# Graph network kernel: the 350-wide one-hot reads a 32-bit iota instead of a 16-bit one

**Profile.** The page is one execution under the profiler, slowest core; times in us unless marked ns, Lnnn a source line. Parts: engine busy times, 40 slices in busy tenths (PEclk is TensorE's granted clock), DMA queues, the critical chain, the costliest instruction groups (busy, mean ns, idle before and its releaser), DMA issues.

```text
span 598.1 us, 14425 instructions
## 1 busy us (share of the span) xinstructions
PE 489.5 (82%) x4288; PEld 396.4 (66%) x4288; DVE 409.7 (69%) x1711; ACT 327.5 (55%) x814; POOL 406.0 (68%) x423
## 2 busy tenths in 40 slices
PE   1399999896897798999769789798989879879970
PEld 0167776684675585787658577586768768668870
DVE  5696867676686588679767658579776767664144
ACT  1376666555565457557655545556665655454125
POOL 6777777777777777777777777677777777770000
PEclk9999999567566868589966887789997999799995
DMA  7523323332323323333332332233332323220003
GB/s 253 142 75 87 86 79 85 80 89 78 89 69 83 86 73 84 87 83 94 80 82 71 82 84 71 71 86 86 83 88 76 85 77 81 76 80 6 2 13 96
DMA packets 74336, 49.05 MB, mean 82 GB/s; under 512 B 53463, under 2 KB 67213, under 8 KB 74125
## 3 DMA queue, kind: packets, MB, share of 16 engines
q0 software_dynamic: 13312, 27.29, 16.3%
q1 hardware_dynamic: 60941, 20.77, 14.0%
HBM read 36.18 MB, written 1.60 MB: 63 GB/s over the span
## 4 chain that ended last, share of the span: by engine, by line
PE 42%; POOL 19%; issue 14%; DVE 12%; DMA 4%; ACT 4%; SPq 4%; DVEq 1%; ACTq 0%
POOL work L775 19%; PE ps L809 11%; PE ps L831 11%; PE ps L846 8%; PE ps L635 3%; PE ps L821 3%; DVE work L908 3%; SPq L769 2%; PE ps L566 2%; ACT AT L964 2%; PE ps L586 2%; DVE work L898 1%; DMA xb<-in_x 1%; DVE work L940 1%; DMA bases<-in_first 1%
## 5 line engine op out<-in xcount | busy, mean ns | idle before, releaser
L775 POOL DMA_INDIRECT work<-in_x,idx x336 | 327.6, 975 | 107.5 <-issue 99.4
L964 ACT CAST AT<-ps 128x350 f32 x416 | 196.8, 473 | 94.8 <-PE ps L849 51.0
L846 PE MATMUL ps<-work 128*128 128x350 f16 x416 | 141.5, 384 | 16.2 <-ACT AT L964 9.6
L908 DVE TENSOR_SCALAR work<-work 128x350 f16<-128x350 f16 x416 | 113.6, 322 | 36.3 <-PE ps L846 30.6
L831 PE MATMUL ps<-work 128*128 128x39 f32 x672 | 114.5, 329 | 28.9 <-issue 28.9
L831 PEld LDWEIGHTS ps<-work 128*128 128x128 f32 x672 | 106.9, 242 | 38.2 <-issue 32.6
L809 PE MATMUL ps<-AT 128*128 128x128 bf16 (+1 forms) x1575 | 112.3, 231 | 0.0
L809 PEld LDWEIGHTS ps<-AT 128*128 128x128 f16 (+1 forms) x1575 | 102.5, 105 | 0.8
L846 PEld LDWEIGHTS ps<-work 128*128 128x128 f16 x416 | 57.0, 137 | 56.7 <-ACT AT L964 29.9
L775 POOL DMA_INDIRECT AT<-in_x,idx x80 | 77.4, 968 | 24.4 <-issue 23.8
L849 PE MATMUL ps<-work 128*128 128x25 f16 x416 | 87.5, 212 | 0.0
(11 more groups left out here) (118 smaller groups left out, 495.1 us busy)
## 6 DMA issues: line engine op xcount, KB each, us to landing
work<-work SPq DMA_DIRECT2D x312, 32.0 KB
work<-in_x,idx POOLq DMA_INDIRECT x336
work<-in_efT SPq DMA_DIRECT2D x52, 64.0 KB
hT<-in_xT SPq DMA_DIRECT2D x1, 1600.0 KB, 10.8
xb<-in_x SPq DMA_DIRECT2D x25, 64.0 KB, 2.2
out<-work SPq DMA_DIRECT2D x6, 256.0 KB
AT<-in_x,idx POOLq DMA_INDIRECT x80
AT<-in_rows SPq DMA_DIRECT2D x1, 512.0 KB, 3.9
```

What stands on the lines that cost most here:

```text
L775: pool.indirect_dma_start(gathered_tile(u, j), None, x, bass.IndirectOffsetOnAxis(idx[:, t:t + 1], 0))\
L846: nc.tensor.matmul(psA[j % 2], own[j], mv[:, j, :], start=True, stop=False, skip_group_check=True).then_inc(mv_used, 1)
L908: nc.vector.tensor_scalar(mv[:, j, :], iota[:, 0:CCOLS], m_key[:, t:t + 1], None, ALU.is_equal).then_inc(mv_done, 1)
L964: nc.scalar.copy(AT[:, :, bass.ds(base[j], CWIN)], psA[j % 2].rearrange("p (a w) -> p a w", w=CWIN)).then_inc(copied, 1)
```

**Timings so far.**

- median of 3 runs: 595.52 us (595.24 to 598.22)
- the profiled execution, its own time: 600.03 us
- span of the profiled execution: 598.1 us
- TensorE busy: 489.5 us (82%)
- VectorE busy: 409.7 us (69%)
- GpSimd busy: 406.0 us (68%)
- ScalarE busy: 327.5 us (55%)
- mean granted TensorE clock: 0.843

**Task.**

```python
# layer 0
e = (edge_feat @ We1 + be1) @ We2 + be2
msg = relu(e + node_feat[src])
pooled = segment_sum(msg, dst, num_segments=3125)
h = (1.0 + eps) * node_feat + pooled
h = relu(bn(h @ Wm1 + bm1)) @ Wm2 + bm2
x = layernorm(x + bn(h))
# layer 1
out1 = x @ W1.T + b1
aggr = segment_sum(x[src], dst, num_segments=3125)
x = layernorm(x + out1 + aggr @ W2.T + b2)
```

**Modification.** A second iota of the same 350 numbers, `iota_w`, is held in 32-bit floats, and the 350-wide comparison reads it; its output stays 16-bit. The tile takes 1,400 bytes of each partition, and the scratch for dynamic DMAs is set to 8,192 bytes (the line before had no such setting). GpSimd fills the new tile at the start, and three wait counts move up by one.

```diff
+        iota_w = sb("iota_w", [P, CCOLS])
...
-                dve.wait_ge(pool_consts, 4)
+                dve.wait_ge(pool_consts, 5)
...
-                    nc.vector.tensor_scalar(mv[:, j, :], iota[:, 0:CCOLS], m_key[:, t:t + 1],
+                    nc.vector.tensor_scalar(mv[:, j, :], iota_w[:, :], m_key[:, t:t + 1],
                                             None, ALU.is_equal).then_inc(mv_done, 1)
...
+            nc.gpsimd.iota(iota_w[:, :], [[1, CCOLS]], base=0, channel_multiplier=0,
+                           allow_small_or_imprecise_dtypes=True).then_inc(pool_consts, 1)
             nc.gpsimd.memset(ident[:, :], 0.0).then_inc(pool_consts, 1)
-            pool.wait_ge(pool_consts, 2)
+            pool.wait_ge(pool_consts, 3)
...
-            dve.wait_ge(pool_consts, 3)
+            dve.wait_ge(pool_consts, 4)
...
-    nc = bacc.Bacc("TRN2", target_bir_lowering=False, num_devices=1)
+    nc = bacc.Bacc("TRN2", target_bir_lowering=False, num_devices=1, dynamic_dma_scratch_size=8192)
```

**Estimate beforehand.** Three chains were taken to share the main loop: TensorE (42%), GpSimd's gathers (19%), VectorE (12%). VectorE's 5 us plus 1 to 3 us for gathers, less perhaps 2 us for buffers, gave about +5 us: 600.5 us, range 594 to 611.

**Effect.** The kernel now needs 2.0% more time.

The changed kernel takes 607.47 us (median of 4 runs, 607.26 to 609.40) against 595.80 us for the kernel before (4 runs, 595.24 to 598.22). The ratio is 1.0195, with a 95% interval of 1.016 to 1.023: slower by 11.7 us.

The account below looks back on a forecast made before the run.

Parts of the forecast that it names:

- The comparison's own cost: 350-wide one-hot on VectorE: reading 32-bit adds 91 ns to each comparison, to about 413 ns.
- The gathers: GpSimd's gathers in the main loop: longer VectorE comparisons hold them longer, adding 1 to 3 us.
- VectorE's chain: Main loop: VectorE's 12% of the chain holds this line for 20 us, some 60 comparisons, adding 5 us.
- the forecast way: Whole kernel: slower, about +5 us; chance 0.60 for slower by over 0.5%.
- Buffers that take something back: Main loop: buffers ahead take back perhaps 2 us of the added time.
- Scratch and second iota: Smaller scratch for dynamic DMAs and the second iota: taken as free.
- The way to a faster kernel: Gathers lose their excess over 940 ns, held up less by 32-bit reading: about 591 us; faster by over 0.5%: chance 0.09.

**Why the prediction missed.**

**The main cause.** The change made the kernel slower, by 11.7 us (595.80 to 607.47 us), because the longer comparison holds up GpSimd's gathers, which pace the loop. The gathers' excess over 940 ns, summed over 416 of them, rose from 13.9 to 23.3 us, and the mean of those that meet all four comparisons of a group from 1095 to 1356 ns. With the iota laid out as 25 rows of 14 16-bit numbers the comparison was nearly as long (386 against 401 ns median) but held no gather up (of the 21 that met four of them, none took more than 949 ns), and the kernel took 598.66 us beside 598.19 us for the kernel before: no measurable loss.

**The comparison's own cost: right.** The prediction expected 91 ns more, to 413 ns (its rounded terms, 0.5 less 0.23 ns an element, would give 95). The mean rose from 322 to 407 ns, and where the comparisons stand back to back the distance from start to start rose from 223 to 313 ns.

**The gathers: right mechanism, a term far too small. This is the step that made the sum miss.** The prediction allowed 1 to 3 us for gathers held up by VectorE, since it took them to pace only part of the loop, and gave no other working. Their excess grew by 9.4 us. Two things were missing in the term. First, four comparisons follow without a break, so a hold grows by up to four times 90 ns: from 0.98 to 1.34 us for the run of four. A memset ahead of each comparison broke the runs up, the longest gather fell from 1729 to 1144 ns, and the ratio to the kernel before from 1.0195 to 1.0030.

Second, GpSimd had little slack. In the trace of before it issues 416 gathers at 973 ns with 305 ns between most of them, from 3.4 to 537.7 us. It waited 7.2 us, 11 times, for buffers to come free, and only 3.8 us of that is over the usual 305 ns. Such an engine paces the loop, though it stood for only 19% of the chain of waits that ended last. The sum can be followed in two profiled executions, of the changed kernel (607.46 us) and of the same kernel with the 16-bit iota read again (597.28 us, 1.8 us below its median): the gathers together take 10.9 us longer, the pauses between them 2.1 us less, and the last gather starts at 543.3 instead of 534.6 us, some 8.7 us later. The spans are 605.6 and 595.4 us, so 8.7 of the 10.2 us are there before the last gather starts. What makes the other 1.5 us stays open.

**VectorE's chain: the main term, and the runs don't bear it out.** The prediction took VectorE's 12% of the chain, gave this line its part by busy time, 20 us or some 60 comparisons, and made 5 us of it. The chain's own list has the line at 2.5%, which is 15 us. With the same added length in the layout of 25 rows of 14 the kernel lost 0.15% (between -0.2 and +0.5%, so -1 to +3 us). Its gathers also had 3.2 us less excess than those of before, which may hide a cost of about that size, so VectorE's own part isn't shown to be nothing; it is not what made the change slow. VectorE had waits to fill: its idle time ahead of these comparisons fell from 36.3 to 19.6 us in the changed kernel. And its share of the chain followed no loss: it was 16% in the run with 25 rows of 14 and 21% in the changed kernel with memsets, at 1.0015 and 1.0030 of the time of before. A share of the chain says where it ran in one execution, not that more work there moves the end. That the time moved the forecast way rests in good part on this term, and so partly on luck.

**Buffers that take something back: right in size.** The prediction took off 2 us. The pauses of GpSimd beyond the usual 305 ns were 3.8 us before and none in the changed kernel; against the kernel with the 16-bit iota read again they took back 2.1 us.

**Scratch and second iota: nearly right.** They were taken as free. With the 16-bit iota read again the ratio is 1.0046 (1.0011 to 1.0082), so they may cost 0.6 to 5 us; the gathers don't show it (excess 12.4 us), and which of the parts it is stays open.

**The way to a faster kernel** was that reading 32-bit makes VectorE hold GpSimd up less, which would have given about 591 us. It held GpSimd up for longer. The width of the values isn't the cause: with 16-bit values at every other element, where the comparison took 398 ns, gathers went up to 1672 ns and the time to 606.81 us beside 599.10 us.

By the Trainium skill, SBUF — State Buffer, section Who interferes with whom, VectorE in a mode with two ports and GpSimd share a pair of ports, whichever issues first gets the pair for its whole instruction, and the other fully blocks. By that rule both the 16-bit comparison and the 32-bit one hold GpSimd up, and the slower one for longer; the trace agrees, with gathers of up to 1364 ns before and 1729 ns after where the usual one takes 944. In the other direction the trace shows less than the rule: 408 of the changed kernel's 416 comparisons overlap a gather and only 40 of them took over 431 ns, so a gather doesn't block VectorE for all of its 944 ns.

**What to carry to other kernels.**

When GpSimd issues indirect DMAs nearly without a pause, as here with 305 ns between gathers of 944, look at it as the engine that paces the loop however small its share of the chain is, and price VectorE's operations by how long they hold it up as well as by their own time. Compare median and maximum of the gathers' durations: a plain median with a long tail (944 and 1729 ns) says that something blocks a few, and the timeline shows what ends when they do. Here runs of such VectorE operations without a break did the harm. A memset between them, or a layout of 25 rows of 14 that let the gathers through, removed most of the loss even though VectorE had more work than in the kernel before.

**What the runs showed of the hardware.**

- Of the 27 gathers of the changed kernel that met a whole run of four comparisons, 18 ended 114 to 117 ns after the last of them, so their length depends on when they began: 1195 to 1729 ns.
- There is a second, shorter hold, at a gather's beginning. In the kernel with the iota in 25 rows of 14, 50 of the 51 gathers over 1,000 ns (1340 ns at most) ended 810 to 823 ns after the end of another VectorE instruction, mostly one with two inputs. In the kernels before and after the change, 68 and 65 gathers ended so after some VectorE instruction, the comparison among them.
- The layout decides whether a comparison holds GpSimd. With 25 rows in and one row of 350 out, the 16-bit comparison took 386 ns in place of 309 ns, and the 21 gathers that met four of them averaged 944 ns; with every other element in and one row out it took 398 ns, and 21 such gathers averaged 1245 ns.
- VectorE is held as well, but briefly: the changed kernel's comparisons range from 383 to 616 ns, and 34 of the 40 over 431 ns ended 160 to 170 ns after a gather's end. Those in 25 rows of 14 range from 377 to 399 ns.
- A memset of 84 columns, 128 ns long by its own record, moved the comparisons of a group only some 10 ns further apart (323 against 313 ns from start to start), since the records of neighbouring VectorE instructions overlap.
